# Cross-attention with scores of head pairs in four banks, weighing per head with a column of ones, and K and V in one bank

## The edit

The scores of a batch become eight products of 32 rows by 64 columns in four banks, all made before the mask; a group is now one pair of heads out of each 64 columns, and the host reorders the columns of Wv and the rows of Wo to match. Weighing is done head by head: 32 products with 17 columns, of which the last is a column of ones, so that the sum of a row comes out of TensorE and ScalarE's exponentials give no sums. GpSimd copies the last probability of each row, which VectorE adds to that sum. VectorE scales all four groups in one instruction and turns the output with its own transpose in blocks of 32 by 32, which replaces two transposes on TensorE. Keys and values share a bank, and so do the two halves of the transposed probabilities; the steps are reordered for it. The copy of `turned4` moves from ScalarE to VectorE. Some buffers of the experts take other banks and places.

```diff
 
-        ps_k = bank("ps_k")
-        ps_v = bank("ps_v")
-        ps_s = [bank("ps_s0"), bank("ps_s1")]
-        ps_p = [bank("ps_p0"), bank("ps_p1")]
+        ps_kv = bank("ps_kv")
+        ps_s = [bank(f"ps_s{i}") for i in range(4)]
+        ps_p = bank("ps_p")
         ps_o = bank("ps_o")
...
         xt = sb("xt", [P, D])
         xn1 = sb("xn1", [P, D])
...
+        row_sum = sb("row_sum", [P, GROUPS])
         row_inv = sb("row_inv", [P, GROUPS])
         probT = over("probT", "area", place1(2, HI) + 8 * JM, [P, 2, GROUPS * P])
-        attn = sb("attn", [P, D])
+        attn = sb("attn", [P, BT, GROUPS * HD])
+        attn_turned = sb("attn_turned", [P, BT, 2, S])
 
...
-                g.tensor_tensor(qd[:, b, :, :].rearrange("p c (h s) -> p c h s", h=HG),
-                                q[:, :, b * S:(b + 1) * S].unsqueeze(2).to_broadcast([P, 2, HG, S]),
-                                head_mask[:, :].unsqueeze(1).unsqueeze(3).to_broadcast([P, 2, HG, S]), ALU.mult).then_inc(qd_done, 1)
+                g.tensor_tensor(qd[:, b, :, :].rearrange("p c (h s) -> p c h s", h=HP),
+                                q[:, :, b * S:(b + 1) * S].unsqueeze(2).to_broadcast([P, 2, HP, S]),
+                                head_mask[:, :].unsqueeze(1).unsqueeze(3).to_broadcast([P, 2, HP, S]), ALU.mult).then_inc(qd_done, 1)
+
+            def keep_last_prob(n, k):
+                pool.wait_ge(exp_done, n + 1)
+                pool.wait_ge(o_done, n - 1 if not (isinstance(n, int) and n < 2) else 0)
+                alone(pool)
+                g.tensor_copy(last_prob[:, k % 2, :], prob[:, :, JM:J].rearrange("p g o -> p (g o)")).then_inc(last_prob_kept, 1)
...
+                    if in_tiles(T):
+                        keep_last_prob(n, k)
                     if in_tiles(T) and exists(T, k + 2):
                         split_ctx(*later(T, k, 2))
+                    if k == 1 and has_local:
+                        scale_of(2, T - 2)
+                    if k == 1 and has_out:
+                        scale_of(1, T - 1)
...
-            def exponentials(n, k, half):
-                for g in (2 * half, 2 * half + 1):
+            def exponentials(n, k):
+                for g in range(GROUPS):
                     act.wait_ge(s_masked, GROUPS * n + g + 1)
-                    last = a.activation(prob[:, g, :], prob[:, g, :], ACT.Exp, bias=neg_max[:, g:g + 1], scale=-1.0,
-                                        accum_out=row_sum[:, k % 2, g:g + 1])
-                    last.then_inc(exp_done, 1)
+                    last = a.activation(prob[:, g, :], prob[:, g, :], ACT.Exp, bias=neg_max[:, g:g + 1], scale=-1.0)
+                last.then_inc(exp_done, 1)
...
             def copy_v(n, k):
                 act.wait_ge(v_filled, n + 1)
-                a.copy(v[:, k % 2, :, :].rearrange("p t d -> p (t d)"), ps_v[:, :]).then_inc(v_copied, 1)
+                a.copy(v[:, k % 2, :, :, 0:HD], ps_kv[:, :].rearrange("p (t h e) -> p t h e", t=2, h=HEADS)).then_inc(v_copied, 1)
...
-                if k == 2 and (has_out or has_local):
-                    act.wait_ge(m_filled, turn(T, 4) + 1)
-                    lo, hi = (0 if has_out else 2 * P), (4 * P if has_local else 2 * P)
-                    a.copy(turned4[:, lo:hi], ps_m[:, lo:hi]).then_inc(m_emptied, 1)
...
-            def mask_scores(T, n, k, half):
-
-                dve.wait_ge(s_filled, 2 * n + half + 1)
-                if half == 0:
-                    dve.wait_ge(mask_in[k], 16 * (T + 1))
+            def mask_scores(T, n, k, groups):
+
+                dve.wait_ge(s_filled, n + 1)
+                dve.wait_ge(mask_in[k], 16 * (T + 1))
+                dve.wait_ge(last_prob_kept, n)
                 alone(dve)
-                for r in range(2):
-                    g = 2 * half + r
-                    d.tensor_tensor_reduce(prob[:, g, :], ps_s[r][:, 0:J], mask_add[:, k, :], -(HD ** -0.5), 3.0e38,
-                                           ALU.add, ALU.min, neg_max[:, g:g + 1]).then_inc(s_masked, 1)
+                for r in groups:
+                    d.tensor_tensor_reduce(prob[:, r, :], ps_s[r][:, 0:J], mask_add[:, k, :], -(HD ** -0.5), 3.0e38,
+                                           ALU.add, ALU.min, neg_max[:, r:r + 1]).then_inc(s_masked, 1)
 
             def finish_batch(T, k):
 
                 n = BT * T + k
-                dve.wait_ge(exp_done, GROUPS * (n + 1))
-                d.reciprocal(row_inv[:, :], row_sum[:, k % 2, :]).then_inc(inv_done, 1)
+                weighed = ps_o[:, 0:GROUPS * BLOCK].rearrange("p (g e) -> p g e", e=BLOCK)
+                dve.wait_ge(last_prob_kept, n + 1)
+                dve.wait_ge(o_filled, n + 1)
+                alone(dve)
+                d.tensor_tensor(row_sum[:, :], weighed[:, :, HD:BLOCK].rearrange("p g o -> p (g o)"),
+                                last_prob[:, k % 2, :], ALU.add).then_inc(sum_done, 1)
+                dve.wait_ge(sum_done, n + 1)
+                d.reciprocal(row_inv[:, :], row_sum[:, :]).then_inc(inv_done, 1)
                 dve.wait_ge(inv_done, n + 1)
-                dve.wait_ge(o_filled, n + 1)
                 if k == 0 and not (isinstance(T, int) and T < 1):
-                    dve.wait_ge(m_filled, turn(T, 1) + 1)
-                for h in range(HG):
-                    p0 = h * S
-                    last = d.tensor_tensor(
-                        attn[k * S:(k + 1) * S, :].rearrange("p (g h e) -> p g h e", g=GROUPS, h=HG)[:, :, h, :],
-                        ps_o[p0:p0 + S, 0:D].rearrange("p (g h e) -> p g h e", g=GROUPS, h=HG)[:, :, h, :],
-                        row_inv[p0:p0 + S, :].unsqueeze(2).to_broadcast([S, GROUPS, HD]), ALU.mult)
-                last.then_inc(o_done, 1)
+                    dve.wait_ge(attn_turned_done, T)
+                d.tensor_tensor(attn[:, k, :].rearrange("p (g e) -> p g e", e=HD), weighed[:, :, 0:HD],
+                                row_inv[:, :].unsqueeze(2).to_broadcast([P, GROUPS, HD]), ALU.mult).then_inc(o_done, 1)
 
             def copy_probT(n):
-                dve.wait_ge(p_filled[0], n + 1)
-                d.tensor_copy(probT[:, 0, :], ps_p[0][:, :]).then_inc(p_copied[0], 1)
+                dve.wait_ge(p_filled, 2 * n + 1)
+                d.tensor_copy(probT[:, 0, :], ps_p[:, :]).then_inc(p_copied[0], 1)
 
...
+                if k == 2 and (has_out or has_local):
+                    dve.wait_ge(m_filled, turn(T, 4) + 1)
+                    lo, hi = (0 if has_out else 2 * P), (4 * P if has_local else 2 * P)
+                    d.tensor_copy(turned4[:, lo:hi], ps_m[:, lo:hi]).then_inc(m_emptied, 1)
...
+                    dve.wait_ge(o_done, BT * T)
+                    d.transpose(attn_turned[:, :, :, :].rearrange("p b c s -> p (b c s)"),
+                                attn[:, :, :].rearrange("p b d -> p (b d)")).then_inc(attn_turned_done, 1)
+                    dve.wait_ge(attn_turned_done, T)
                     d.tensor_tensor(attnT[:, :, :].rearrange("p c (b s) -> p c b s", b=BT),
-                                    ps_m[:, 0:2 * P].rearrange("p (c b s) -> p c b s", c=2, b=BT),
+                                    attn_turned[:, :, :, :].rearrange("p b c s -> p c b s"),
                                     last_vT[:, :, bass.ds(BT * (T - 1), BT)].unsqueeze(3).to_broadcast([P, 2, BT, S]),
-                                    ALU.add).then_inc(m_emptied, 1)
...
-                    if in_tiles(T):
-                        mask_scores(T, n, k, 0)
-                    if k == 0 and has_q:
-                        normalise(0, T + 1, xt[:, :], xn1[:, :], xn1_done)
                     if k == 2 and has_local:
                         normalise(2, T - 2, x3n[:, 0:D], x3n[:, D:2 * D], xn3_done)
                     if k == 2 and has_out:
                         normalise(1, T - 1, x2[:, :], xn2[:, :], xn2_done)
+                    if in_tiles(T):
+                        mask_scores(T, n, k, range(3))
+                    if k == 0 and has_q:
+                        normalise(0, T + 1, xt[:, :], xn1[:, :], xn1_done)
+                    if k == 2:
+                        middle(T, k)
+                    if in_tiles(T):
+                        mask_scores(T, n, k, range(3, 4))
                     if not first and exists(T, k - 1) and not (isinstance(T, int) and BT * T + k > B):
                         finish_batch(T if k else T - 1, (k - 1) % BT)
-                    if in_tiles(T):
-                        mask_scores(T, n, k, 1)
-                    middle(T, k)
+                    if k != 2:
+                        middle(T, k)
                     if in_tiles(T):
                         copy_probT(n)
...
             def keys(n, buffer):
                 pe.wait_ge(split_done, n + 1)
-                pe.wait_ge(k_copied, n)
+                pe.wait_ge(v_copied, n)
                 for half in range(2):
                     for i, (c, w, r) in enumerate(chunks(wkv_hi, wkv_lo)):
```

(134 more changed lines are left out.)

12 lines of the change are left out of this document (4 added, 8 removed).

## The program it belongs to

```python
x = x + xattn(layernorm(x), ctx, mask, Wq, Wk, Wv, Wo)
x = x + local_attention(layernorm(x), ...)
x = x + mixture_of_experts(layernorm(x), ...)

def xattn(x, context, mask, Wq, Wk, Wv, Wo):        # the part that the change touches
    q, k, v = x @ Wq, context @ Wk, context @ Wv    # each split into 16 heads of 16
    scores = einsum('bhid,bhjd->bhij', q, k) * 16 ** -0.5
    attn = softmax(where(mask, scores, -max), axis=-1)     # over 257 context rows
    return einsum('bhij,bhjd->bhid', attn, v) as rows of 256 @ Wo
```

## Where the time went without the edit

| | |
|---|---|
| time, median of 3 runs | 898.0 us (892.69 to 898.39) |
| time of the profiled execution | 897.9 us |
| its span | 896.2 us |
| mean granted clock of TensorE | 0.965 |
| TensorE matmul busy | 786.3 us (88%) |
| ScalarE busy | 484.2 us (54%) |
| GpSimd busy | 452.6 us (51%) |
| VectorE busy | 444.2 us (50%) |

### One profiled run, no edit

How to read it: one execution, slowest core, us unless ns; L and a number is a source line. 1 busy time by engine, 2 the same in 40 slices (tenths; PEclk the granted TensorE clock), 3 DMA queues, 4 the chain that set the end, 5 groups by cost and what they waited for, 6 DMA issues and landing times.

```text
span 896.2 us, 21492 instructions
## 1 busy us (share of the span) xinstructions
PE 786.3 (88%) x6752; PEld 670.5 (75%) x6753; DVE 444.2 (50%) x1303; ACT 484.2 (54%) x1326; POOL 452.6 (51%) x483
## 2 busy tenths in 40 slices
PE   3988998998999989989899998389799988997995
PEld 2777887887778878878788778268678876886884
DVE  1455566565655565566556563791751273128000
ACT  2554564555555556555556550346646664664663
POOL 5345334443443343433543460166876777678653
PEclk9899999999999999999999999689999999999998
DMA  6121221221222222322222154112712541144100
GB/s 187 47 66 55 69 68 53 70 64 55 68 64 70 60 57 70 76 46 69 72 68 65 44 193 166 36 70 82 276 59 76 180 148 39 65 152 146 31 6 1
DMA packets 55000, 73.76 MB, mean 82 GB/s; under 512 B 5839, under 2 KB 40688, under 8 KB 54962
## 3 DMA queue, kind: packets, MB, share of 16 engines
q1 hardware_dynamic: 49716, 60.96, 22.9%
q0 software_dynamic: 2944, 8.13, 3.0%
q10 hardware_dynamic: 2304, 4.20, 1.2%
HBM read 66.91 MB, written 7.27 MB: 83 GB/s over the span
## 4 chain that ended last, share of the span: by engine, by line
issue 37%; PE 31%; POOL 20%; ACT 3%; DVE 3%; DMA 2%; SPq 1%; POOLq 1%; ACTq 1%; DVEq 0%
PE ps_s L1323 9%; POOL ctx_raw L531 6%; PE ps_k L1298 3%; PE ps_o L1343 3%; POOL rstd L553 3%; POOL qd L543 3%; PE ps_p L1298 2%; PE ps_k L1090 2%; PE ps_v L1098 2%; POOL y L632 2%; PE ps_s L1109 1%; POOL h_lo L622 1%; POOL slot_x L608 1%; POOL out_dram L637 1%; PE ps_p L1133 1%
## 5 line engine op out<-in xcount | busy, mean ns | idle before, releaser
L682 ACT ACTIVATE prob<-prob,neg_max 128x257 f32<-128x257 f32 x256 | 128.4, 503 | 190.5 <-DVE neg_max L868 190.5
L538 POOL TENSOR_TENSOR ctx_parts<-ctx_raw,ctx_parts 128x512 fp32r<-128x512 f32 x64 | 81.5, 1273 | 285.7 <-ACT ctx_parts L677 285.7
L1109 PE MATMUL ps_s<-kT,qd 64*128 64x257 f32 x512 | 91.1, 433 | 28.0 <-DVE neg_max L868 27.5
L868 DVE CUSTOM_DVE_ANT_0 prob<-ps_s,mask_add 128x257 f32<-128x257 f32 x256 | 98.8, 423 | 16.0 <-PE ps_s L1109 7.7
L1075 DVE CAST w<-w_raw 128x2048 fp32r<-128x2048 f32 (+1 forms) x27 | 40.8, 1512 | 125.5 <-DMA w_raw<-in_L_ffn_W_dram 125.5
L890 DVE COPY probT<-ps_p 128x512 f32<-128x512 f32 x64 | 44.2, 691 | 115.5 <-PE ps_p L1133 115.5
L1090 PE MATMUL ps_k<-ctx_parts,wkv_hi 128*128 128x256 f32 x512 | 89.6, 304 | 10.3 <-DVE wkv_hi L957 10.3
L1323 PE MATMUL ps_s<-w,h_hi 128*128 x368 | 89.1, 394 | 4.1 <-issue 2.3
L1078 DVE TENSOR_TENSOR w<-w_raw,w 128x2048 fp32r<-128x2048 f32 (+1 forms) x32 | 82.6, 2592 | 0.9
L1090 PEld LDWEIGHTS ps_k<-ctx_parts,wkv_hi 128*128 128x128 f32 x512 | 74.2, 199 | 11.4 <-issue 10.6
L622 POOL TENSOR_TENSOR h_lo<-v,h_hi 128x512 fp32r<-128x512 f32 x46 | 71.3, 1558 | 22.2 <-ACT h_hi L785 22.2
(11 more groups left out here) (186 smaller groups left out, 1620.4 us busy)
## 6 DMA issues: line engine op xcount, KB each, us to landing
w_raw<-in_L_ffn_W_dram SPq DMA_DIRECT2D x24, 1024.0 KB, 7.7
ctx_raw<-in_ctx_turned_dram SPq DMA_DIRECT2D x64, 256.0 KB, 3.4
mask_add<-mask_dram SPq DMA_DIRECT2D x64, 128.5 KB, 3.3
rows_dram<-x3n ACTq DMA_DIRECT2D x16, 256.0 KB, 3.7
w_raw<-in_L_ffn_W_dram SPq DMA_DIRECT2D x8, 512.0 KB, 3.9
xt<-in_x_dram SPq DMA_DIRECT2D x16, 128.0 KB, 2.5
xr<-in_x_dram SPq DMA_DIRECT2D x16, 128.0 KB, 3.3
slot_x<-rows_dram,slot_ids POOLq DMA_INDIRECT x23, 4.0
```

Source lines behind the costliest of these rows:

```text
L538: g.tensor_tensor(ctx_parts[:, b % 2, 2:4, :], ctx_raw[:, b, :, :], ctx_parts[:, b % 2, 0:2, :].bitcast(F32), ALU.subtract).then_inc(split ...
L682: last = a.activation(prob[:, g, :], prob[:, g, :], ACT.Exp, bias=neg_max[:, g:g + 1], scale=-1.0, accum_out=row_sum[:, k % 2, g:g + 1])
L868: d.tensor_tensor_reduce(prob[:, g, :], ps_s[r][:, 0:J], mask_add[:, k, :], -(HD ** -0.5), 3.0e38, ALU.add, ALU.min, neg_max[:, g:g + 1]). ...
L1109: last = t.matmul(ps_s[r][:, 0:J], qd[rs, k, half, :], kT[rs, half, 0:J], start=True, stop=True)
```

## Measured

The kernel now needs 7.5% less time.

The changed kernel takes 826.96 us, median of four runs (825.32 to 829.5), against 897.37 us before in the runs beside it: a ratio of 0.9247, with a 95% interval of 0.9216 to 0.9278. All of the gain lies in the attention loop. From the first weighing to the last it took 506.6 us before and 436.5 us now, 70.1 us less; a pass of four batches went from 32.6 to 27.8 us. What follows the last weighing takes 360 us now and 357 us before; over all runs of this document it took 353 to 364 us, so that small gains are read more surely from the length of a pass than from the whole time.

A forecast was written before the change was run, and what follows sets the result against it. TensorE, busy for 92.28 of 100 us, was taken to bound the attention loop. The terms summed to -0.41 us a batch, times 64 about -26 us, giving 871 us, with a range of 838 to 894 us.

The forecast's parts named there:

- Weighing: TensorE in the attention loop: 64 narrow instructions instead of 32 take 1.7 us instead of 1.15 us, +0.55 us a batch.
- Scores: TensorE in the attention loop: eight tiles filling the array take about 0.75 us instead of 1.26 us, -0.5 us a batch.
- The wait of the second half for the mask: TensorE between the halves of the scores: this wait, 17.6 us over 49 batches, has no cause any more, -0.36 us.
- The transposes of `xn`: TensorE's 12.9 us wait for their normalisation shrinks, as that now comes ahead of the mask: -0.2 us a batch.
- Shared banks and order: Shared banks put copies between keys, values and both transposes; the new order hides most of it: +0.1 us a batch.
- The way to a slower kernel: Weighing keeps 36 ns each (+1.15 us), shared banks add 0.3 us of waits: +0.4 us a batch, about 923 us.

## Looking back

### Why the prediction was wrong

The direction was right, and the size was not: 871 us (838 to 894 us) was forecast, and 827 us measured. The step that failed is the price of the weighing.

- **Weighing, forecast +0.55 us a batch.** It was thought that 64 instructions of 17 columns take 1.7 us where 32 of 64 columns took 1.15 us, because the pace of 36 ns for each instruction would fall only in part. They take 0.66 us, 10 ns each. With the weighing alone put back to wide products it takes 1.11 us, near its old price, and the kernel 835.62 us; the forecast's other terms, -0.96 us a batch or 61 us, would give 837 us. So without this term the rest of the sum comes out about right in total. From that run one can work out what the forecast price would have given: 0.6 us more a batch is 2.4 us on a pass of 28.48 us, so 30.9 us against 27.8 us, and with 16 passes about 876 us, near to the forecast. That is worked out, not run. The Trainium skill, in "TensorE: Matmul & The Clock Gate", section "Back-to-back issue gap", gives matmuls of 1 to 64 columns a floor of about 25 ns; 64 of them would be 1.6 us by an estimate from it. The trace of this kernel, with 0.66 us for the 64 on four tiles side by side, differs, and the measurement decides.
- **Scores, forecast -0.5 us a batch.** Right in kind, a little too large: two halves of 0.63 us became 0.84 us, -0.42 us. Four large tiles in four banks take 1.07 us, and the kernel 849.93 us with them, about 22 us more, of which 16.4 us lie in the loop.
- **The wait of the second half for the mask, forecast -0.36 us a batch.** Right by the trace: 1.41 us of a pass of four batches are gone. With the scores back in two banks the wait is back: in three steps of four it takes over half of the 0.4 us that the cheap weighing saves, as the second half starts 1.8 us after the first against 2.0 us with the wide weighing.
- **The transposes of `xn`, forecast -0.2 us a batch.** This failed. TensorE still waits 0.72 us a pass for them (8.6 us in 12 passes) against 0.99 us before, -0.07 us a batch. The normalisation does come ahead of the mask, but VectorE in turn waits for GpSimd's `rstd` (8.4 us in 12 passes), and TensorE, with less to do ahead of it, arrives sooner: with the wide weighing put back, no wait for them is left from 100 to 450 us.
- **Shared banks and order, forecast +0.1 us a batch.** About right: transposing in two blocks costs 0.30 us and the wait for the exponentials 0.19 us a pass, 0.12 us a batch. The two transposes of the output, 0.31 us a pass, were left out of the sum; their going makes up for over half of it.
- **The way to a slower kernel** was that weighing keeps 36 ns an instruction. It did not come about.

The main cause of the measured outcome is that all scores of a batch are made at once in four banks, without the wait for the mask between two halves. With the scores alone back in two banks of large tiles the kernel takes 914.57 us, 1.0258 times the kernel before, and the whole gain is gone. Making the same large tiles at once in four banks brings 849.93 us; splitting them in eight small tiles brings the rest to 827 us. A part of the step from two banks to four is TensorE's granted clock: with two banks it fell to its lower level behind the long wait for the mask in seven of twelve passes, about 10 us in all by an estimate of 1.4 us for each. Passes at a clock of 1.00 leave that out:

| kernel | pass of four batches, us |
|---|---|
| before | 32.6 |
| changed, but two banks, large tiles and wide weighing | 33.0 |
| changed, but two banks and large tiles | 32.4 |
| changed, but large tiles (four banks) | 28.8 |
| changed | 27.8 |
| changed, but wide weighing | 28.5 |

So the four banks are worth 3.6 us of the 4.8 us that a pass lost. Not all of it is the banks alone: with two banks, the new order of VectorE's work makes the second half of the scores in one step of four start 2.8 to 3.4 us after the first, against 2.4 us in the kernel before. Four banks in the old order were not run. The cheap weighing is the second cause by the trace, 1.86 us of 4.62 us a pass, but worth about 0.65 us a pass and 11 us in all beside the four banks, since over half of it comes back as waits for `xn` and the exponentials. Beside two banks the kernel gains nothing by it (914.57 us against 913.0 us with the wide weighing): 0.4 to 0.5 us a pass is kept at equal clock, and lost to the lower clock.

### What to carry to other kernels

Work that was made cheaper gives back only what the next wait does not take: find the buffer that frees the engine first, and then make the work cheap. A sum of TensorE's own times says where time went; what a piece is worth shows only when that piece alone is put back, as here, where 1.7 us of weighing a pass cost 0.65 us. When two kernels take the same time, compare their granted clocks before calling the difference between them worthless: here a saving of 0.4 to 0.5 us a pass was hidden by a clock that fell in one of the two. And measure the pace of small matmuls in the shape that they will have, before carrying over nanoseconds for each instruction from another shape.

### What the runs showed of the hardware

The pace of the weighing in four shapes, from its start to that of the next work on TensorE, float32 with 128 rows of contraction, at a granted clock of 1.00:

| output rows of a tile | columns | instructions | time, us | ns each |
|---|---|---|---|---|
| 64 | 68 | 32 | 1.11 | 35 |
| 64 | 17 | 32 | 1.04 | 33 |
| 32 | 68 | 64 | 1.10 | 17 |
| 32 | 17 | 64 | 0.66 | 10 |

Fewer columns help much only with the narrow tiles (0.44 us against 0.07 us), and narrow tiles only with fewer columns. That would fit two limits, of which the larger holds: the stream of columns, and something that goes with the width of a tile, such as the loading of its weights. The second was not measured by itself.

Eight tiles of 32 by 64 with 257 columns are done in 0.69 us (16 instructions), where two tiles of 64 by 128 took 0.70 us (4 instructions): the eight small tiles run beside one another and take no longer than the two large ones. The Trainium skill, in "TensorE: Matmul & The Clock Gate", section "Measured speedup vs the span model", counts about 4 ns for each further tile. The trace agrees that further tiles cost little: it shows no added time for six more.
